# A two-layer attention and expert kernel: experts on tokens sorted into tiles of one expert

## The edit

Only the two chosen experts are computed for a token. In each half, 1,024 choices (512 tokens x 2) are sorted by expert into 15 tiles of 128 slots, so that each tile belongs to one expert (8 full tiles' worth of choices, and up to 7 more for partly filled ones); all 15 are always computed. `ranks` and `place` find the slot of each choice, `select` makes 0/1 matrices on VectorE (two tiles in three) or GpSimd, and `arrange` multiplies the tokens by them, which collects and transposes a tile's tokens. The expert numbers go into registers (`load_experts`). `hidden` makes both parts of the hidden values on VectorE, `leave` scales a tile's output and adds its bias, SyncE stores it to DRAM, and `gather` fetches each token's two rows by 8 indirect DMAs per half, which `combine` weights and adds. All splitting of expert weights now stands ahead of the loop of 30 tiles in VectorE's program. The queries of the first half, their 16 score tiles and maxima now stand behind the loop, and the ternary weights are made and transposed during the second attention.

```diff
-    EARLY = 2
+    TOPK = 2
+    TK = HT * TOPK + E - 1
+    NTILE = 2 * TK
+    TG = (TK + 1) // 2
+    RING_RAW = RING_H = 3
+    RING_O = 4
+    CHUNK = 4
+    NCHUNK = (TK + CHUNK - 1) // CHUNK
+    W1_SELF, W1_POOL, W2_POOL = 1, 3, 2
+    RING_SEL = 7
+    SEL_AHEAD = 5
...
+            for K in range(NTILE):
+                h, k = divmod(K, TK)
+                sp.wait_ge(v_o, K + 1)
+                sp.dma_start(o_scr[h][k * P:(k + 1) * P, :], o_sb[:, K % RING_O, :]).then_inc(d_ow[K % RING_O], 16)
+                if K == 9:
+                    sp.wait_ge(g_kpart, 1)
+                    sp.dma_start(k_scr, part[:]).then_inc(d_kw, 16)
+                if K >= TK and K - TK < TERMS:
+                    sp.wait_ge(d_kw, 16)
+                    key_rows(K - TK)
...
+            def gather(h):
+                for i in range(RING_O):
+                    pool.wait_ge(d_ow[i], 16 * len(range(i, (h + 1) * TK, RING_O)))
+                if h == 0:
+                    pool.wait_ge(p_v1, 2)
+                else:
+                    pool.wait_ge(v_x2, 1)
+                for i in range(HT):
+                    t = h * HT + i
+                    for c in range(TOPK):
+                        nc.gpsimd.indirect_dma_start(gat[:, c, i, :], None, o_scr[h],
+                                                     bass.IndirectOffsetOnAxis(pos[:, c, t:t + 1], 0)).then_inc(d_og[h], 16)
+
...
+            selects(0, RING_SEL)
+            gate_power(0)
+            pool.wait_ge(a_w2hi, 1)
+            for e in range(W2_POOL):
+                low_of(w2_hi, w2_lo, w2_raw, col(SW2), slice(e * FC, (e + 1) * FC))
+            selects(RING_SEL, TK)
+            gate_power(1)
...
+            gather(0)
+            power(4)
+            for i in range(2):
+                query_rest(0, i)
+            gather(1)
...
+            def ranks(h):
+                pe.wait_ge(c_rank, 1)
+                pe.wait_ge(v_chosen, h + 1)
+                o = bank[:, 6 + h, 2 * HT * E:(3 * HT + 1) * E]
+                picks = chosen[:, h].rearrange("p t e -> p (t e)")
+                mm(o[:], before_f[:], picks, start=True, stop=False)
+                for s in range(1, HT + 1):
+                    n = min((HT + 1 - s) * E, HT * E)
+                    ins = mm(o[:, s * E:s * E + n], ones_f[:], picks[:, 0:n], start=False, stop=(s == HT))
...
+            def arrange(G):
+                h, g = divmod(G, TG)
+                if g == 0:
+                    pe.wait_ge(a_xhi, h + 1)
+                    pe.wait_ge(v_xlo, h + 1)
+                pe.wait_ge(a_xT, G - 1) if G >= 2 else pe.wait_ge(a_x2T, G + 1)
+                o = bank[:, 2 + G % 2, :]
+                at = 0
+                for k in group_slots(G):
+                    K = h * TK + k
+                    pe.wait_ge(v_sel, selected(K, True)) if vector_selects(K) else pe.wait_ge(g_sel, selected(K, False))
+                    for s in range(2):
+                        for t in range(HT):
+                            ins = mm(o[:, at * P:(at + 1) * P], xs_all[:, h * HT + t, s * D:(s + 1) * D], sel[:, K % RING_SEL, t, :],
+                                     start=(at == 0 and t == 0), stop=(k == group_slots(G)[-1] and s == 1 and t == HT - 1))
+                        at += 1
...
+            def inner(K, e):
+                h, k = divmod(K, TK)
+                G = h * TG + k // 2
+                pe.wait_ge(a_xT, G + 1)
+                if K >= 2:
+                    pe.wait_ge(a_gelu, FC * (K - 1))
+                x = xT[:, 2 * (G % 2) + k % 2, :]
...
+                for c in range(FC):
+                    hi = w2_hi[:, bass.ds(e * FC + c, 1), :].rearrange("p a d -> p (a d)")
+                    lo = w2_lo[:, bass.ds(e * FC + c, 1), :].rearrange("p a d -> p (a d)")
+                    mm(o, h_hi[:, K % RING_H, c, :], hi, start=(c == 0), stop=False)
+                    mm(o, h_hi[:, K % RING_H, c, :], lo, start=False, stop=False)
+                    ins = mm(o, h_lo[:, K % RING_H, c, :], hi, start=False, stop=(c == FC - 1))
+                ins.then_inc(p_o, 1)
 
...
+            def outer(K, e):
+                pe.wait_ge(v_h, K + 1)
+                if K >= 2:
+                    pe.wait_ge(v_o, K - 1)
+                o = bank[:, 4 + K % 2, 0:D]
+                for c in range(FC):
+                    hi = w2_hi[:, bass.ds(e * FC + c, 1), :].rearrange("p a d -> p (a d)")
+                    lo = w2_lo[:, bass.ds(e * FC + c, 1), :].rearrange("p a d -> p (a d)")
+                    mm(o, h_hi[:, K % RING_H, c, :], hi, start=(c == 0), stop=False)
+                    mm(o, h_hi[:, K % RING_H, c, :], lo, start=False, stop=False)
+                    ins = mm(o, h_lo[:, K % RING_H, c, :], hi, start=False, stop=(c == FC - 1))
+                ins.then_inc(p_o, 1)
 
...
+            arrange(0)
+            for K in range(NTILE):
+                h, k = divmod(K, TK)
+                if k == 0:
+                    pe.wait_ge(v_eid, h + 1)
+                if k % CHUNK == 0:
+                    for i, value in enumerate(load_experts(ENGINE.PE, K)):
+                        ids[K + i] = value
+                if k % 2 == 0 and h * TG + k // 2 + 1 < 2 * TG:
+                    arrange(h * TG + k // 2 + 1)
+                inner(K, ids[K])
+                if K == 2:
+                    pe.wait_ge(v_w2lo, E - W2_POOL)
+                    pe.wait_ge(g_wlo, W1_POOL + W2_POOL)
+                if K >= LAG:
+                    outer(K - LAG, ids[K - LAG])
+                if K in (3, 4):
+                    values_product(K - 3)
...
+                if K == NTILE - 1:
+                    queries_T(0)
+            for K in range(NTILE - LAG, NTILE):
+                outer(K, ids[K])
+            queries(0)
+            for w in range(QT * NG):
                 score(w)
...
+            def gelu(K, e):
+                act.wait_ge(p_z, K + 1)
+                if K >= RING_RAW:
+                    act.wait_ge(v_h, K - RING_RAW + 1)
...
+                    fn(h_raw[:, K % RING_RAW, c, :], bank[:, K % 2, c * P:(c + 1) * P], ACT.Gelu, scale=col(DESC),
                        bias=cols[:, bass.ds(R_B1 + e * FC + c, 1)]).then_inc(a_gelu, 1)
...
+            def place(h):
+                hs = slice(h * HT, (h + 1) * HT)
+                ranks = bank[:, 6 + h, 2 * HT * E:3 * HT * E].rearrange("p (t e) -> p t e", e=E)
+                counts = bank[:, 6 + h, 3 * HT * E:(3 * HT + 1) * E]
+                dve.wait_ge(p_rank, h + 1)
+                own(tt(less[:].rearrange("p a (e t) -> p a e t", t=HT), limits[:],
+                       counts.rearrange("p (a e b) -> p a e b", a=1, b=1).to_broadcast((P, E, E, HT)), ALU.is_lt))
+                own(red(starts[:], less[:], AX.X, ALU.add))
+                own(stt(base[:], starts[:].rearrange("p (a e) -> p a e", a=1).to_broadcast((P, HT, E)), float(P), ranks, ALU.mult, ALU.add))
+                own(tt(spots[:], lg[:, 1:3, hs], base[:].rearrange("p (a t) e -> p a t e", a=1).to_broadcast((P, TOPK, HT, E)), ALU.mult))
+                own(red(pos_w[:], spots[:], AX.X, ALU.add))
+                r, beyond = far[:, 0], far[:, 1]
+                own(tt(r, pos_w[:].rearrange("p c (t a) -> p c t a", a=1).to_broadcast((P, TOPK, HT, TK)),
+                       tile_at[:].rearrange("p (a b k) -> p a b k", a=1, b=1).to_broadcast((P, TOPK, HT, TK)), ALU.subtract))
+                own(ts(beyond, r, float(P), -FAR, ALU.is_ge, ALU.mult))
+                own(tt(r, r, beyond, ALU.add))
+                tt(rel[:, h], r[:, 0], r[:, 1], ALU.max).then_inc(v_rel, 1)
+                cp(pos[:, :, hs], pos_w[:]).then_inc(v_pos, 1)
+                own(tt(passed[:], starts[0:1, 1:E].rearrange("p (a e) -> p a e", a=1).to_broadcast((1, CHUNK * NCHUNK, E - 1)),
+                       count_up[:].rearrange("p (k a) -> p k a", a=1).to_broadcast((1, CHUNK * NCHUNK, E - 1)), ALU.is_le))
...
+            def select(K):
+                h, k = divmod(K, TK)
+                if K >= RING_SEL:
+                    dve.wait_ge(p_xT, group_of(K - RING_SEL) + 1)
+                for t in range(HT):
+                    ins = ts(sel[:, K % RING_SEL, t, :], lane[:], rel[:, h, t, k:k + 1], None, ALU.is_equal)
+                ins.then_inc(v_sel, 1)
+
+            def hidden(K):
+                dve.wait_ge(a_gelu, FC * (K + 1))
+                if K >= RING_H:
+                    dve.wait_ge(p_o, K - RING_H + 1)
+                raw, hi, lo = [t[:, K % RING_H].rearrange("p c n -> p (c n)") for t in (h_raw, h_hi, h_lo)]
+                own(ts(hi, raw, col(SH), None, ALU.mult))
+                stt(lo, raw, col(SH), hi, ALU.mult, ALU.subtract).then_inc(v_h, 1)
+
+            def leave(K, e):
+                dve.wait_ge(p_o, K + 1)
+                if K >= RING_O:
+                    dve.wait_ge(d_ow[K % RING_O], 16 * (K // RING_O))
+                stt(o_sb[:, K % RING_O, :], bank[:, 4 + K % 2, 0:D], col(OSC), b2_all[:, bass.ds(e, 1), :].rearrange("p a d -> p (a d)"),
```

(119 more changed lines are left out.)

513 lines of the change are left out of this document (246 added, 267 removed).

## What the kernel has to compute

```python
x = x + xattn0(layernorm(x), ctx)                      # one head, causal
xt = layernorm(x).reshape(-1, 128)                     # 1024 tokens
topk_logits, topk_idx = top_k(xt @ Wg.T, 2)            # 8 experts
w = softmax(topk_logits)
gates = zeros((1024, 8)).at[rows, topk_idx].add(w)
h = gelu(einsum('th,ehi->tei', xt, W1) + b1)           # W1: 8 x 128 x 512
o = einsum('tei,eih->teh', h, W2) + b2                 # W2: 8 x 512 x 128
x = x + einsum('te,teh->th', gates, o)
x = x + xattn1(layernorm(x), ctx)                      # 16 heads of width 8
x = x + ternary_ffn(layernorm(x))                      # 128 -> 512 -> 128
```

## Baseline

| | before |
|---|---|
| device time, median of 3 runs | 286.48 us (284.83 to 290.13) |
| the profiled execution: its own time, its span | 289.23 us, 287.2 us |
| mean granted TensorE clock | 0.81 |
| busy: TensorE matmul, VectorE, ScalarE, GpSimd | 218.9, 225.3, 185.8, 139.1 us |

### One profiled run, no edit

The page is one execution under the profiler, slowest core; times in us unless marked ns, Lnnn a source line. Parts: engine busy times, 40 slices in busy tenths (PEclk is TensorE's granted clock), DMA queues, the critical chain, the costliest instruction groups (busy, mean ns, idle before and its releaser), DMA issues.

```text
span 287.2 us, 5568 instructions
## 1 busy us (share of the span) xinstructions
PE 218.9 (76%) x2037; PEld 159.0 (55%) x2037; DVE 225.3 (78%) x492; ACT 185.8 (65%) x325; POOL 139.1 (48%) x123
## 2 busy tenths in 40 slices
PE   2696949957869988998799547449898956886826
PEld 2375627735546656665577423337666845774715
DVE  0868968899999968998999997918878798577250
ACT  2258746976627948778688018649786968888202
POOL 1700156799980000998600013846977787347210
PEclk9979985989979979999999968855555795585577
DMA  6995333320005552002700000270000000000000
GB/s 184 323 275 158 99 95 92 86 63 14 3 1 153 73 71 36 0 2 69 98 0 3 0 7 2 83 88 2 2 1 8 2 21 7 0 21 0 3 18 18
DMA packets 13288, 15.68 MB, mean 55 GB/s; under 512 B 850, under 2 KB 8512, under 8 KB 13264
## 3 DMA queue, kind: packets, MB, share of 16 engines
q1 hardware_dynamic: 13264, 15.36, 22.5%
HBM read 9.72 MB, written 2.20 MB: 41 GB/s over the span
## 4 chain that ended last, share of the span: by engine, by line
DVE 23%; PE 21%; issue 8%; ACT 5%; POOL 3%; DMA 3%; SPq 1%; POOLq 0%; DVEq 0%; ACTq 0%
DVE area L1135 7%; PE bank L584 4%; PE bank L678 3%; DVE nm L1164 3%; DVE acc L1144 3%; PE bank L738 3%; DVE xn L975 3%; DMA w_raw<-q_scr 2%; POOL area L398 2%; ACT area L916 2%; ACT area L913 2%; DVE area L1247 1%; DVE area L1133 1%; DMA q_scr<-part 1%; DVE st L964 1%
## 5 line engine op out<-in xcount | busy, mean ns | idle before, releaser
L398 POOL TENSOR_TENSOR area<-area 128x512 f16<-128x512 f32 x47 | 55.6, 1201 | 32.5 <-ACT area L916 32.4
L1135 DVE SCALAR_TENSOR_TENSOR area<-area,sc 128x512 f16<-128x512 f32 x64 | 63.0, 1004 | 6.7 <-ACT area L828 6.1
L839 ACT ACTIVATE area<-bank,cols,sc 128x512 f32<-128x512 f32 x64 | 49.3, 774 | 28.4 <-PE bank L511 17.1
L526 PE MATMUL bank<-w_hi,area 128*128 128x128 f16 (+1 forms) x256 | 49.9, 228 | 8.4 <-DVE area L1135 8.1
L317 POOL TENSOR_TENSOR rstd<-vps,minus_half 128x4 f32<-128x4 f32 (+1 forms) x10 | 9.6, 962 | 95.4 <-DVE vps L969 95.2
L1164 DVE TENSOR_REDUCE nm<-bank 128x2 f32<-128x512 f32 x64 | 42.0, 683 | 13.3 <-PE bank L584 13.2
L527 PE MATMUL bank<-w_lo,area 128*128 128x128 f16 (+1 forms) x256 | 49.4, 228 | 0.0
L528 PE MATMUL bank<-w_hi,area 128*128 128x128 f16 (+1 forms) x256 | 49.4, 228 | 0.0
L913 ACT ACTIVATE area<-bank 128x512 f32<-128x512 f32 x64 | 39.1, 611 | 13.6 <-PE bank L678 11.1
L916 ACT ACTIVATE area<-bank 128x512 f16<-128x512 f32 x64 | 39.2, 613 | 0.0
L584 PE MATMUL bank<-k_st,w_raw 96*128 96x256 bf16 x128 | 30.3, 337 | 11.2 <-DVE nm L1164 7.5
(11 more groups left out here) (199 smaller groups left out, 441.9 us busy)
## 6 DMA issues: line engine op xcount, KB each, us to landing
k_st<-part SPq DMA_DIRECT2D x1, 3264.0 KB
w_raw<-in_L_ffn_W SPq DMA_DIRECT2D x1, 2048.0 KB, 9.3
k_st<-k_scr SPq DMA_DIRECT2D x12, 128.0 KB
w_raw<-q_scr SPq DMA_DIRECT2D x12, 128.0 KB, 4.4
k_scr<-part SPq DMA_DIRECT2D x1, 768.0 KB, 3.3
q_scr<-part SPq DMA_DIRECT2D x2, 384.0 KB, 2.9
ctx_sb<-in_ctx SPq DMA_DIRECT2D x1, 512.0 KB, 4.2
x_sb<-in_x SPq DMA_DIRECT2D x1, 512.0 KB, 5.4
```

Of the source, the lines that this page charges most:

```text
L398: nc.gpsimd.tensor_tensor(pT_lo[:, m % 6, :], pT[:, m % 4, :], pT_hi[:, m % 6, :], ALU.subtract).then_inc(g_plo, 1)
L526: mm(o, h_hi[:, par, c, tok], hi, start=(c == 0 and t == 0), stop=False)
L839: fn(h_raw[:, c, :], bank[:, c, :], ACT.Gelu, scale=col(DESC), bias=cols[:, bass.ds(R_B1 + e * FC + c, 1)]).then_inc(a_gelu, 1)
L1135: stt(h_lo[:, par, c, :], h_raw[:, c, :], col(SH), h_hi[:, par, c, :], ALU.mult, ALU.subtract).then_inc(v_hlo, 1)
```

## A guess before measuring

VectorE's work was taken to bound the expert stage; loop end at 150 plus 18, 11 and 6 us put the exponentials at 185 us, 13 us late, before an unchanged 115 us attention: 299 us, range 282 to 315.

## On the chip

The edit cost 17.0% of the run time.

The changed kernel takes 335.05 us (333.37 to 337.37, 4 runs) where the kernel before took 287.37 us (284.83 to 290.13, 4 runs): 1.170 times the time, with a 95% interval of 1.157 to 1.183. The profiled execution has a span of 334.4 us against 287.2.

What follows compares the result with a forecast made beforehand.

Steps and rivals of the forecast that it cites:

- VectorE bounds the stage before, and the tiles take half of its work away: Expert stage: VectorE at nine tenths in most slices from 7 to 22; the change takes away about half of this work.
- The first hidden tile comes at 70 us: Ahead of the loop: two routings, two placements and ten low parts of weights delay its start from 40 to 70 us.
- Thirty tiles take 72 us and the rest 8, so the loop ends at 150: Expert loop: 30 tiles at some 2.4 us with waits; gates, values, sums and statistics add 8 us.
- The first half's queries stand bare for 18 us: Behind the loop: the queries' road, 20.9 us for the second half before, loses its cover; 18 us are left bare.
- The 16 maxima take 11 us and the maxima's trip through DRAM 6: Behind the queries' road: 16 row maxima at 0.68 us take 11 us, their own trip through DRAM 6 us.
- The second attention and what follows keep their 115 us: Second attention: keeps its length of 115 us; the ternary weights on GpSimd may cost 1 or 2 us.
- the forecast 185 us: Start of the second attention's exponentials: 150 + 18 + 11 + 6 = 185 us instead of 172, 13 us late.
- The strongest way to the other side: Loop from 62 to near 130 us at 2.0 us a tile; about 279 us; chance of over 2% faster 0.16.
- a selection: Tiles on VectorE: in two tiles of three, four small selections at about 0.15 us.
- the ten low parts of weights: Ahead of the loop: ten low parts of the expert weights take 8 to 10 us.

## Review

### Why the prediction was wrong, though its direction was right

Main cause. The changed kernel takes 335.05 us instead of 287.37 because it saves 17.5 us in the expert stage (120.4 to 102.9 us) and puts 31.7 us more ahead of the stage and 29.1 us more between it and the second attention. 29.3 of the 47.7 us are waiting that the order of the new program makes: with the gates (the weights of the chosen experts) computed later, the gathers of output rows left out and the first half's queries read early, the kernel took 305.75 us. The rest was read from the traces and only in part tried: routing and placing for two halves, weight splitting that must be finished before any tile, a wait for a weight load in the first attention, and 16 score tiles with their row maxima that used to be made during the expert stage.

The points in turn:

- *VectorE bounds the stage before, and the tiles take half of its work away.* Half right. VectorE was busy for 111.9 of the stage's 121 us before and for 71.8 of 103 after, and the low parts fell from 63.0 to 26.1 us. But the high parts that ScalarE had made moved to VectorE (16.1 us after, 7.6 before), selections (17.1) came, output scalings and two sums (10.3 and 4.6) took the place of the gated sums (17.9), and routing, weight splitting and 11 us of row maxima now stand outside the stage. Over the whole kernel VectorE's busy time fell only from 225.3 to 219.6 us.
- *The first hidden tile comes at 70 us.* It came at 74.9: nearly right. The prediction had no term for the first attention, and this ended 5.3 us later than before (its first result at 32.50 instead of 27.23 us), since ScalarE waits 5.1 us for the load of the W2 weights ahead of its exponentials. No run took this wait away. In the one placement that was tried, the time ahead of the loop couldn't be hidden either: with the second half's routing beside tiles 3 to 7, the loop began 7.6 us earlier and the kernel took 325.6 us, against 325.9 with the late gates alone; with that routing left out it took 320.8 us.
- *Thirty tiles take 72 us and the rest 8, so the loop ends at 150.* This is the step that failed: the last output came at 177.7 us, 28 us later, of which 4.9 are the late start, and the loop took 102.9 us instead of 80. The step added up durations of VectorE, 2.4 us a tile, and put the waits for other engines and for DMAs at next to nothing. Three things were in its place. First, VectorE stood 6.7 us for a gate whose power was queued on GpSimd behind selections, which in turn waited for TensorE; with the gates behind tile 8 the kernel gained 9.1 us. Second, the first half's sum stands inside the loop and waits for the stores and for the gather, and tile 27 came 14.0 us after tile 26; without the gathers 6.4 us went. The gather itself was late: it started at 147.1 us, 14.7 us behind the first half's last output, as GpSimd had other work ahead of it in its order. Third, the undisturbed pace was 2.7 us a tile (from 102.55 us, tile 6, to 156.67 us, tile 26), and VectorE didn't set it: with all selections after the seventh tile left out, 11 us of VectorE's work, the pace stayed at 2.7 us, and its wait for ScalarE grew from 13.5 to 24.6 us. (Its tile 26 even started 1.0 us later than with the late gates alone; the 5.1 us which it gained lie behind that, where the gathered rows came earlier.) TensorE was busy for 50.3 of the 56 us from 100 to 156 us, at a granted clock of 0.97, VectorE for 44.7 and ScalarE for 36.9. The prediction counted nothing for TensorE's work in a tile. That this sets the pace is likely by the traces, and not tested.
- *The first half's queries stand bare for 18 us* (made, stored to DRAM and read back in another layout). Right: from the last output at 177.7 us to the first row maximum at 195.7 it was 18.0 us. With these queries read early the changed kernel gained 12.3 us, the kernel before 0.0 (ratio 0.9996).
- *The 16 maxima take 11 us and the maxima's trip through DRAM 6.* The first took 11.0 us. The second took 10.0, from the last maximum at 206.8 to the first exponential at 216.8. ScalarE's order puts the copy of the second half's transposed tokens ahead of the first exponential, and that waits for the second half's sum and normalisation, which now stand in the same place. This term was 4 us too small. Of these, 1.3 us are a misread row: the prediction took 172.3 us for the first exponential before, but this row is the load of ScalarE's function table (1.28 us), and the first exponential came at 173.55 us.
- *The second attention and what follows keep their 115 us.* From the first exponential it was 117.6 us (113.7 before). What made the 3.9 us wasn't tried. The ternary weights are now made on GpSimd in this part, whose busy time went from 64.9 to 74.3 us there. The granted clock over the part was 0.63 instead of 0.65; in the kernel whose first half's queries are read early it was 0.67, and the part still took 117.0 us, so the clock alone doesn't explain it.

Together, the exponentials started 31.8 us later than the forecast 185 us: 27.7 from the loop's end and 4.0 from the trip. The strongest way to the other side (tiles at 2.0 us, 279 us in all) was far off: even with the three waits taken away, the loop took 87.3 us for 30 tiles, 2.9 us each. Small terms were off without weight: a selection takes VectorE 0.18 us where 0.15 was put, and the ten low parts of weights 6.8 us where 8 to 10 were put. The forecast of 299 is the kernel before plus the 13 us by which the exponentials were to be late; the sum of the steps, 185 and 115, gives 300.

Left open: whether the first half's gather, sum and queries, which could start from 132 us on, would find their cover again at an earlier place in the loop, and the 16 score tiles, which stand bare for 11 us, with them; what TensorE's work costs a tile; and what the late exponentials of the first attention cost. How much the DMAs of the keys' rows slow the stores and the gather that run beside them wasn't tried either.

### What to carry to other kernels

A change inside one stage can cost the cover that this stage gives to others: the same road (here queries, DRAM and back, 21 us) cost 0.0 us before and 12.3 us after. List what runs beside the stage, and for each item where the new program's order lets it start, on every engine that it passes. When one engine's work in a stage is cut, add up the others' too, as the next one may be close behind (here TensorE, busy for 50.3 of 56 us inside the loop). In a pipeline of tiles over four engines, count each in-order wait of the program's order as well as durations: a number needed much later, asked for too early, cost 9 us here.

### What the runs showed of the hardware

- One low part of a weight (128 x 512) on GpSimd took 7.33 us, from 64.86 to 72.19 us, while VectorE ran ten low parts with two inputs in a row (64.4 to 71.1 us). The other four took 1.2 us each (12.0 us in all for five). The Trainium skill ("SBUF — State Buffer", section "SBUF: two separate sides") says that VectorE's operations with two inputs in SBUF and GpSimd's operations that read SBUF share one pair of ports, which one of them holds for its whole instruction while the other is blocked. The trace agrees that one blocks the other, and it shows more: GpSimd's operation waited not for one but for all ten of VectorE's, and ended 1.1 us behind the last of them. It goes the other way too: a small VectorE operation with two inputs (128 x 120) took 1.11 us beside a low part of GpSimd at 62.2 us, and 0.28 us at 52.8 us.
- An indirect DMA of 128 rows takes some 0.95 us of GpSimd (the first of the eight 1.45), and they follow one another every 1.25 us: 10.2 us for eight. The last was issued at 156.37 us and its data had landed 9.7 us later, at 166.1, where the median of all sixteen is 4.2 us. At that time the keys' rows (12 DMAs of 128 KB) and the tiles' stores were under way; a store took 10.6 us to land in the stretch from 136 to 170 us and 1.5 us in the median of the whole run. These are the rows of GpSimd's timeline:

```profile
155.12 0.94 POOL L451 DMA_INDIRECT ctxT<-o_scr,pos  x1 [0.31 <-issue]
156.37 0.95 POOL L451 DMA_INDIRECT ctxT<-o_scr,pos  x1 [0.30 <-issue]
```

  The Trainium skill ("Perfetto Trace Analysis", section "DMA Instruction — SWDGE (GPSIMD)") says that the recorded end of such an instruction is the end of writing its descriptors, and not of moving the data. The trace agrees: 0.95 us in the row, 9.7 us to the landing.
- A 0/1 selection of 128 x 128 in f16 took VectorE 0.18 us in a row of four (0.73 us for four) and GpSimd 0.69 us in the mean.
